# Where the input rows of a diagonal recurrence are rounded to f16: ScalarE or GpSimd

## The chip, the cores and the metric

The kernel runs on the 8 cores of one Trainium2 chip, each with its own images and with no exchange between them. The metric is the device time in microseconds of the slowest core. The engines are TensorE (PE; its weight loads are PEld), VectorE (DVE), ScalarE (ACT), GpSimd (POOL) and SyncE (SP).

## The reference

The network has four layers, each `x = x + layer(gn(x))` on 16 images of 64 channels and 56x56 pixels, where `gn` is a normalization over groups of two channels. L0 is an attention over pixels, L1 and L3 are deformable convolutions. The change lies in L2, a diagonal LSTM that runs once from the left and once on the mirrored image:

```python
xs = einsum('oc,bchw->bohw', w_i2s * mask, shift(x)) + b_i2s   # row h moved right by h columns
def step(carry, x_t):                                          # 56 + 56 - 1 = 111 diagonals
    h_prev, c = carry
    h_next = concatenate([h_prev[1:], zeros])
    s2s = h_prev @ k0.T + h_next @ k1.T + b_s2s
    i, f, g, o = split((x_t + s2s) @ w_ih.T + bias, 4)
    c = sigmoid(f) * c + sigmoid(i) * tanh(g)
    h_new = sigmoid(o) * tanh(c)
    return (h_new, c), h_new
```

## The kernel before, in words

A core owns two images and computes two more as a halo, since h_next reaches into the next image. Three stages follow one another: L0 and L1 for two pairs of images, the recurrence (`scan`, L1072), and L3 for the core's own pair. Each has a block of its own, in which the five engines run their instruction lists and wait for each other by semaphores only.

In the recurrence the 128 partitions are 64 channels of the left scan and 64 of the mirrored one. A column is one image row; there are at most 222 of them, and from the second step on one less in each. The products run in f16, with every f32 operand split into a high part (rounded to f16) and a low part (the rest). There are 111 steps, and one is a ring:

- TensorE: `state` (L1276) multiplies the parts of the last h by 128x128 weights, 24 products a step (L1281), onto what `inputs` (L1251) has put into PSUM a step ahead from the bias (L1266) and the input rows (L1270). `turn` (L1286) transposes the last h.
- ScalarE: four gates (L1330), then, when VectorE has made c, its tanh (L1333), then `keep` (L1318) copies the turned h (L1324) for SyncE to store.
- VectorE: i times g (L1417, and L1419 for the halo), f times c (L1423), their sum (L1426); after the tanh the high part of h (L1430), h in f32 (L1434), its low part (L1437).

Step t needs input row t, as long as t is below 56. The rows come in eight blocks of seven. VectorE normalizes a block (L1153, from L1149) into `normed`, which holds two blocks of four images; by `block_due` (L1158) it takes one image in each of the steps 7r-9 to 7r-6 for block r, from block 2 on, and block 1 in steps 0 to 2. Each row is then split: `high_row` (L1176) rounds it to f16 and `low_row` (L1182) subtracts that from the f32 row. Both write into `normed_parts`, sorted by diagonal, in two pieces of 4(56-h) and 4h columns for row h (`slots`, L1165), with a step of 448 bytes from pixel to pixel. ScalarE rounds (L1179): rows 0 to 3 ahead of the steps, then row t+4 at the end of its step t, behind tanh and `keep`. The subtraction (L1185) is VectorE's for rows 0 to 3 and GpSimd's from row 4 on; GpSimd waits for nothing but the rounding. After the rows GpSimd waits for the stored h of 96 steps and adds it to the images (`add_h`, L128: L133 and L138). TensorE waits in `inputs` for the row's two parts (L1258, L1259), VectorE before it overwrites half of `normed` (L1444, L1445).

Of the kernel before, what the change touches and what calls it, by code (L numbers as in the profile page):

```python
# [20 lines left out]
ACT = mybir.ActivationFunctionType  # L21
# [1050 lines left out]
def scan(nc, sem, PS, K, x2, x2_stats, hs, H_IMAGES, x2_own, wts, images):  # L1072
# [7 lines left out]
    with ExitStack() as ctx:  # L1080
# [3 lines left out]
        def sm(name):  # L1084
            return sem("l_" + name)
# [42 lines left out]

        zeroed = sm("zeroed"); x_loaded = [sm(f"x_loaded{r}") for r in range(BLOCKS)]; own_loaded = sm("own_loaded"); own_added = sm("own_added"); prep = sm("prep"); prep_mm = sm("prep_mm")
        own_dve = sm("own_dve"); moments_ready = sm("moments_ready"); group_mm = sm("group_mm"); var_ready = sm("var_ready")  # L1130
        std_ready = sm("std_ready"); normed = sm("normed"); high_ready = sm("high_ready"); low_ready = sm("low_ready")
        gate_mm = sm("gate_mm"); gate_ready = sm("gate_ready"); c_ready = sm("c_ready"); tanh_ready = sm("tanh_ready")
        h_high = sm("h_high"); h_whole = sm("h_whole"); h_low = sm("h_low"); h_kept = sm("h_kept"); h_turned = sm("h_turned")
        h_stored = [sm(f"h_stored{n}") for n in range(H_BUFS)]; h_loaded = [sm(f"h_loaded{n}") for n in range(len(LOADS))]
# [38 lines left out]
            row = h % BROWS * W  # L1173
            return G[:, h // BROWS % 2, :, row + px.start:row + px.stop]

        def high_row(act, h):  # L1176
            act.wait_ge(normed, images * (h // BROWS + 1))
            for px, out in slots(HIGH, h):
                ins = act.activation(out, row_of(h, px), ACT.Copy)  # L1179
            ins.then_inc(high_ready, 1)  # L1180

        def low_row(eng, h):  # L1182
            eng.wait_ge(high_ready, h + 1)
            for (px, out), (_, high) in zip(slots(LOW, h), slots(HIGH, h)):
                ins = eng.tensor_tensor(out, row_of(h, px), high, ALU.subtract)  # L1185
            ins.then_inc(low_ready, 1)

        @block.sync
        def _(sp):
# [28 lines left out]
        @block.gpsimd  # L1218
        def _(pool):
            pool.memset(HP[:, :, :, :], 0.0).then_inc(zeroed, 1)  # L1220
            pool.memset(A[:, :, :, :, :], 0.0).then_inc(zeroed, 1)
            pool.memset(BIAS[:, :], 0.0).then_inc(zeroed, 1)

            for h in range(AHEAD, H):
                low_row(pool, h)

            pool.wait_ge(own_loaded, 16 * OWN_IMAGES)
            for n in range(LOADS.index(MERGE_STEPS) + 1):
                pool.wait_ge(h_loaded[n], 16 * 2 * OWN_IMAGES)
            pool.wait_ge(own_added, add_h(pool, x2_own, H_IMAGES, 0, MERGED, own_added, 0))  # L1230

        @block.tensor
        def _(pe):

            pe.wait_ge(prep, 5)
            for n in range(3):
                pe.matmul(PS[:, 4 + n, 0:4 * C], L[:, n].rearrange("o a c -> o (a c)"), K.w_ihT[:, :], start=True, stop=True)
            for g in range(4):
                mm = pe.matmul(PS[:, 7, g:g + 1], WTD[:, g, :], BS[:, :], start=True, stop=True)
            mm.then_inc(prep_mm, 1)  # L1240

            pe.wait_ge(prep, 7)
            pe.transpose(PS[0:4, 0, 0:P], GBIAS[:, :], K.ident[:, :]).then_inc(prep_mm, 1)
            pe.wait_ge(moments_ready, 2)
            for a in (0, 1):
                mm = pe.matmul(PS[:, 7, 64 + 2 * PAIRS * a:64 + 2 * PAIRS * (a + 1)], K.image_mean[:, a, :],
                               MOM[:, :, :].rearrange("p i s -> p (i s)"), start=True, stop=True)
            mm.then_inc(group_mm, 1)
            pe.wait_ge(prep, 8)

            def inputs(t):  # L1251

                lo, hi = span(t)
                r0, r1 = rows(t)
                seen = -(-hi // H)
                if t < H:

                    pe.wait_ge(high_ready, t + 1)  # L1258
                    pe.wait_ge(low_ready, t + 1)  # L1259
                for q in range(4):  # L1260

                    back = t - 2 if q < 2 else t - 1
                    if back >= 0:
                        pe.wait_ge(gate_ready, 4 * back + q + 1)
                    wide = seen * H - lo
                    pe.matmul(gate_psum(t, q, lo, wide), BIAS[:, :], column_ap(PICK[:, :], q, [[0, wide]]),  # L1266
                              start=True, stop=False, skip_group_check=True)
                    out = column_ap(PS[:, bank(t, q), :], r0, [[H, seen], [1, r1 - r0]])
                    for w, x in PASSES:
                        mm = pe.matmul(out, A[:, 0, ORDER[q], w, :],  # L1270
                                       column_ap(GX[:, x, t % W, 0, :], r0, [[H, seen], [1, r1 - r0]]),
                                       start=False, stop=(t == 0 and (w, x) == PASSES[-1]), skip_group_check=True)
                    if t == 0:
                        mm.then_inc(gate_mm, 1)

            def state(t, q, part):  # L1276

                lo, hi = span(t)
                for n in (0, 1):
                    for w in ((HIGH, LOW) if part == HIGH else (HIGH,)):  # L1280
                        mm = pe.matmul(gate_psum(t, q, lo, hi - lo), A[:, 1 + n, ORDER[q], w, :],  # L1281
                                       HP[:, (t - 1) % 2, part, lo + n:hi + n], start=False, stop=(part == LOW and n == 1),
                                       skip_group_check=True)
                return mm

            def turn(t):  # L1286


                pe.wait_ge(h_whole, t + 1)
                if t >= 2:  # L1290
                    pe.wait_ge(h_kept, t - 1)
                pe.transpose(PS[0:OWN_COLS, TURN_BANK + t % 2, 0:P], H32[:, t % 2, 0:OWN_COLS], K.ident[:, :]).then_inc(h_turned, 1)

            inputs(0)
            for t in range(STEPS):
                if t:
                    pe.wait_ge(h_high, t)
                    state(t, 0, HIGH)
                    state(t, 1, HIGH)
                    pe.wait_ge(h_low, t)  # L1300
                    state(t, 0, LOW).then_inc(gate_mm, 1)
                    state(t, 1, LOW).then_inc(gate_mm, 1)
                    for q in (2, 3):
                        state(t, q, HIGH)
                        state(t, q, LOW).then_inc(gate_mm, 1)
                    turn(t - 1)
                if t + 1 < STEPS:
                    inputs(t + 1)
            turn(STEPS - 1)

        @block.scalar
        def _(act):
            act.wait_ge(var_ready, 1)
            act.activation(STD[:, :], NVAR[:, :], ACT.Sqrt, bias=K.gn_eps[:, :], scale=-1.0).then_inc(std_ready, 1)
            for h in range(AHEAD):
                high_row(act, h)

            def keep(t):  # L1318

# [6 lines left out]
            for t in range(STEPS):  # L1326
# [6 lines left out]
                act.activation(TC[:, lo:hi], CT[:, lo:hi], ACT.Tanh).then_inc(tanh_ready, 1)  # L1333
                if t:
                    keep(t - 1)
                if t + AHEAD < H:
                    high_row(act, t + AHEAD)
            keep(STEPS - 1)

        @block.vector  # L1340
        def _(v):
# [69 lines left out]
            for t in range(STEPS):  # L1411
# [27 lines left out]
                for r, i in block_due(t):  # L1439
                    if i == 0:  # L1440
                        v.wait_ge(x_loaded[r], 32)
                        if r >= 2:

                            v.wait_ge(high_ready, BROWS * (r - 1))  # L1444
                            v.wait_ge(low_ready, BROWS * (r - 1))  # L1445
                    normalize(v, r, i)


# [152 lines left out]
```

## Time and profile before

| what | value |
|---|---|
| median of 3 runs | 3049.07 us (3042.47 to 3065.02) |
| profiled execution | 3064.9 us |
| its span on the slowest core, core 3 | 3062.8 us |
| spans of the 8 cores | 2876.5 to 3062.8 us |
| busy share of the span, core 3 | PE 56%, PEld 26%, DVE 48%, ACT 29%, POOL 47% |
| the steps of the recurrence on core 3 | from about 1875 us to 2273 us |

The profile shows one execution on the slowest core. Times are microseconds from the start of its span, unless marked ns. A row of a timeline is one instruction, or several alike in sequence (x2), with its start and its length; in square brackets stands the idle time of its engine before it and what ended that. "L1417" is line 1417 of the kernel before; names such as `l_gates` are the recurrence's tiles. PEclk is the clock that was granted to TensorE, 1.00 being its upper level, 2.4 GHz, and 0.50 the lower one, 1.2 GHz. GpSimd's spans are rough.

### The profile page before, as it was taken

How to read it: one execution, taken by the hardware profiler on the slowest of the kernel's cores; microseconds unless marked ns; L12 is line 12 of the kernel's file. 1: busy time of each engine (PE TensorE's matmuls, PEld its weight loads, DVE VectorE, ACT ScalarE, POOL GpSimd, SP SyncE). 2: the span in 40 equal slices, each digit the busy share in tenths (PEclk: the TensorE clock that was granted, in tenths of full speed). 3: DMA queues.
4: the chain of work that ended last, by engine and by line, in shares of the span. 5: the costliest groups of instructions: out<-in, count | busy, mean ns of one | idle time of the engine just before them, and what ended most of it. 6: DMA issues, size and time to landing. Idle time of an engine off the chain costs nothing. (4 is left out here: it accounts for less than half of the span.)

```text
span 3062.8 us, 28374 instructions; the slowest of 8 cores (2876.5 to 3062.8 us)
## 1 busy us (share of the span) xinstructions
PE 1723.2 (56%) x9719; PEld 791.5 (26%) x9719; DVE 1464.7 (48%) x2298; ACT 887.8 (29%) x1787; POOL 1446.4 (47%) x1445
## 2 busy tenths in 40 slices
PE   5999975877877774333334125899843212431322
PEld 3222232222222231111111014788741001110111
DVE  4666643644454464344443336775553423542443
ACT  2544432654554451000000004775421000100000
POOL 0000025566656677777777751330024546675755
PEclk9999986987867885665666557999976555655655
DMA  2000033222222243233333225112123222222222
GB/s 69 1 1 1 1 109 102 82 76 90 92 64 87 87 125 127 91 97 96 97 96 96 91 78 115 28 29 43 32 40 106 78 65 82 87 90 74 91 72 78
DMA packets 160138, 227.12 MB, mean 74 GB/s; under 512 B 87006, under 2 KB 116126, under 8 KB 159358
## 3 DMA queue, kind: packets, MB, share of 16 engines
q0 software_dynamic: 63504, 173.49, 18.4%
q1 hardware_dynamic: 96494, 51.81, 7.0%
q8 instruction: 81, 1.33, 0.2%
q14 instruction: 59, 0.48, 0.1%
HBM read 195.77 MB, written 24.62 MB: 72 GB/s over the span
## 5 line engine op out<-in xcount | busy, mean ns | idle before, releaser
L446 POOL DMA_INDIRECT b_gathered<-table,b_iu x882 | 908.9, 1030 | 899.4 <-issue 614.7
L446 POOL DMA_INDIRECT d_gathered<-table,d_iu x441 | 444.1, 1007 | 316.4 <-issue 107.1
L955 DVE TENSOR_TENSOR b_gathered<-b_gathered,PS 128x2304 f32<-128x2304 f32 x98 | 250.0, 2551 | 340.8 <-DMA b_gathered<-table,b_iu 332.0
L745 ACT ACTIVATE b_weights<-PS 128x896 f32<-128x896 f32 (+1 forms) x350 | 315.1, 911 | 294.5 <-PE PS L560 249.2
L579 PE MATMUL PS<-b_weights,b_values 128*64 128x448 f32 (+1 forms) x1400 | 369.4, 613 | 35.0 <-issue 31.5
L607 PE MATMUL PS<-ident,b_sample 128*128 128x128 f32 (+1 forms) x490 | 105.5, 366 | 432.9 <-DVE b_sample L972 248.8
L607 PE MATMUL PS<-ident,d_sample 128*128 128x128 f32 (+1 forms) x245 | 56.0, 383 | 428.1 <-DVE d_sample L972 226.6
L759 ACT ACTIVATE b_sampleT<-PS 128x512 f32<-128x512 f32 x98 | 58.5, 597 | 736.3 <-PE PS L607 431.8
L1281 PE MATMUL PS<-l_h_parts,l_gate_weights 128*128 128x221 f16 (+62 forms) x2640 | 219.1, 240 | 63.4 <-DVE l_h_parts L1430 57.4
L1059 DVE TENSOR_TENSOR b_weights<-b_weights 128x896 f32<-128x896 f32 (+1 forms) x175 | 189.4, 1091 | 103.5 <-ACT b_weights L745 103.2
L556 PE MATMUL PS<-b_key,b_key_parts 128*128 128x448 f16 (+1 forms) x700 | 211.3, 387 | 48.3 <-ACT b_weights L745 29.0
L1281 PEld LDWEIGHTS PS<-l_h_parts,l_gate_weights 128*128 128x128 f16 x2640 | 188.9, 99 | 87.5 <-DVE l_h_parts L1430 74.1
L759 ACT ACTIVATE d_sampleT<-PS 128x512 f32<-128x512 f32 x49 | 29.3, 597 | 627.7 <-PE PS L607 278.6
L955 DVE TENSOR_TENSOR d_gathered<-d_gathered,PS 128x2304 f32<-128x2304 f32 x49 | 125.0, 2551 | 171.8 <-DMA d_gathered<-table,d_iu 170.2
L617 PE MATMUL PS<-b_sampleT,b_wk 128*64 128x448 f32 x280 | 165.0, 745 | 61.1 <-ACT b_sampleT L760 46.2
L607 PEld LDWEIGHTS PS<-ident,b_sample 128*128 128x128 f32 (+1 forms) x490 | 69.8, 176 | 498.8 <-DVE b_sample L972 271.3
L1330 ACT ACTIVATE l_gates<-PS 128x222 f32<-128x222 f32 (+63 forms) x444 | 125.8, 310 | 104.5 <-PE PS L1281 89.1
L607 PEld LDWEIGHTS PS<-ident,d_sample 128*128 128x128 f32 (+1 forms) x245 | 37.2, 186 | 454.7 <-issue 295.0
L460 PE MATMUL PS<-b_gp,b_ow 128*64 128x448 f32 x252 | 134.0, 693 | 20.7 <-ACT b_sampleT L760 17.5
L1185 POOL TENSOR_TENSOR l_normed_parts<-l_normed,l_normed_parts 128x208 f16<-128x208 f32 (+51 forms) x104 | 69.3, 812 | 160.6 <-ACT l_normed_parts L1179 160.6
L560 PE MATMUL PS<-b_values,b_key_parts 64*128 64x448 f16 (+1 forms) x700 | 136.8, 387 | 0.0
L962 DVE TENSOR_TENSOR b_gathered<-b_gathered 128x1152 f32<-128x1152 f32 x98 | 133.0, 1357 | 2.9
(226 smaller groups left out, 2313.4 us busy)
## 6 DMA issues: line engine op xcount, KB each, us to landing
b_gathered<-table,b_iu POOLq DMA_INDIRECT x882
d_gathered<-table,d_iu POOLq DMA_INDIRECT x441
l_x<-x SPq DMA_DIRECT2D x16, 392.0 KB, 12.8
hs<-l_hT SPq DMA_DIRECT2D x111, 56.0 KB, 1.6
h_images<-hs SPq DMA_DIRECT2D x24, 224.0 KB, 4.8
table<-b_gathered SPq DMA_DIRECT2D x26, 128.0 KB
table<-d_gathered SPq DMA_DIRECT2D x26, 128.0 KB, 2.0
b_x_att<-in_x_dram SPq DMA_DIRECT2D x2, 1568.0 KB, 6.6
```

The lines of the kernel that those rows point to most:

```text
L446: pool.indirect_dma_start(GB[:, g, k, :], None, tables[m], bass.IndirectOffsetOnAxis(ap=ix, axis=0), engine_sem=described).then_inc(gather ...
L460: mm = pe.matmul(PS[0:C, bank, 0:CH], OW[:, k, :], win, start=(k == 0), stop=(k == TAPS - 1), skip_group_check=True)
L556: pe.matmul(PS[0:keys(k), 2 * (k % S_BUFS) + a, 0:CH], STACKED[:, a, ks], TWICE[:, a, px], start=True, stop=False)
L560: mm = pe.matmul(PS[0:keys(k), 2 * (k % S_BUFS) + a, 0:CH], STACKED[HALF[a], a, ks], LOW[HALF[a], px], start=False, stop=True)
L579: mm = pe.matmul(PS[a * C:(a + 1) * C, 4, 0:CH], VT[0:n, k, a * C:(a + 1) * C], AW[0:n, k % A_BUFS, a, :], start=(k == 0), stop=(k == QT - 1),
L607: mm = pe.transpose(PS[0:n, 5, s * P:(s + 1) * P] if s < 4 else LAST_TURNED, S[:, t % 2, s * P:s * P + n], K.ident[:, :])
L617: mm = pe.matmul(PS[a * C:(a + 1) * C, 7, 0:CH], WK[rows, s, :], ST[rows, s, a * CH:(a + 1) * CH], start=(s == 0), stop=(s == 4), skip_gro ...
L745: act.activation(AW[0:n, k % A_BUFS], PS[0:n, 2 * (k % S_BUFS):2 * (k % S_BUFS) + 2, 0:CH], ACT.Relu).then_inc(relu_done, 1)
L955: v.tensor_tensor(g4, g4, w4, ALU.mult).then_inc(weighed, 1)
L962: v.tensor_tensor(gx[:, :, 0:P], gx[:, :, 0:P], gx[:, :, P:2 * P], ALU.add).then_inc(weighed, 1)
L1059: v.tensor_tensor(w, w, w, ALU.mult).then_inc(squared, 1)
L1281: mm = pe.matmul(gate_psum(t, q, lo, hi - lo), A[:, 1 + n, ORDER[q], w, :], HP[:, (t - 1) % 2, part, lo + n:hi + n], start=False, stop=(pa ...
```

## The change

From row 4 on GpSimd rounds the row itself (a `tensor_copy` into the f16 tile), right ahead of its subtraction. It waits for the row's block to be normalized, and its subtraction for its own copy. ScalarE keeps the rounding of rows 0 to 3 and issues none within the steps. The two semaphores of the rows are split into one for rows 0 to 3 and one for the others, so that each is raised by one engine alone; `wait_high` and `wait_low` choose between them.

```diff
--- before.py
+++ after.py
@@ -1128,7 +1128,7 @@
 
         zeroed = sm("zeroed"); x_loaded = [sm(f"x_loaded{r}") for r in range(BLOCKS)]; own_loaded = sm("own_loaded"); own_added = sm("own_added"); prep = sm("prep"); prep_mm = sm("prep_mm")
         own_dve = sm("own_dve"); moments_ready = sm("moments_ready"); group_mm = sm("group_mm"); var_ready = sm("var_ready")
-        std_ready = sm("std_ready"); normed = sm("normed"); high_ready = sm("high_ready"); low_ready = sm("low_ready")
+        std_ready = sm("std_ready"); normed = sm("normed"); first_high = sm("first_high"); first_low = sm("first_low"); high_ready = sm("high_ready"); low_ready = sm("low_ready")
         gate_mm = sm("gate_mm"); gate_ready = sm("gate_ready"); c_ready = sm("c_ready"); tanh_ready = sm("tanh_ready")
         h_high = sm("h_high"); h_whole = sm("h_whole"); h_low = sm("h_low"); h_kept = sm("h_kept"); h_turned = sm("h_turned")
         h_stored = [sm(f"h_stored{n}") for n in range(H_BUFS)]; h_loaded = [sm(f"h_loaded{n}") for n in range(len(LOADS))]
@@ -1173,17 +1173,24 @@
             row = h % BROWS * W
             return G[:, h // BROWS % 2, :, row + px.start:row + px.stop]
 
-        def high_row(act, h):
-            act.wait_ge(normed, images * (h // BROWS + 1))
-            for px, out in slots(HIGH, h):
-                ins = act.activation(out, row_of(h, px), ACT.Copy)
-            ins.then_inc(high_ready, 1)
+        def wait_low(eng, h):
+            if h < AHEAD:
+                eng.wait_ge(first_low, h + 1)
+            else:
+                eng.wait_ge(low_ready, h + 1 - AHEAD)
+
+        def wait_high(eng, h):
+
+            if h < AHEAD:
+                eng.wait_ge(first_high, h + 1)
+            else:
+                eng.wait_ge(high_ready, h + 1 - AHEAD)
 
         def low_row(eng, h):
-            eng.wait_ge(high_ready, h + 1)
+            wait_high(eng, h)
             for (px, out), (_, high) in zip(slots(LOW, h), slots(HIGH, h)):
                 ins = eng.tensor_tensor(out, row_of(h, px), high, ALU.subtract)
-            ins.then_inc(low_ready, 1)
+            ins.then_inc(first_low if h < AHEAD else low_ready, 1)
 
         @block.sync
         def _(sp):
@@ -1222,6 +1229,10 @@
             pool.memset(BIAS[:, :], 0.0).then_inc(zeroed, 1)
 
             for h in range(AHEAD, H):
+                pool.wait_ge(normed, images * (h // BROWS + 1))
+                for px, out in slots(HIGH, h):
+                    ins = pool.tensor_copy(out, row_of(h, px))
+                ins.then_inc(high_ready, 1)
                 low_row(pool, h)
 
             pool.wait_ge(own_loaded, 16 * OWN_IMAGES)
@@ -1255,8 +1266,8 @@
                 seen = -(-hi // H)
                 if t < H:
 
-                    pe.wait_ge(high_ready, t + 1)
-                    pe.wait_ge(low_ready, t + 1)
+                    wait_high(pe, t)
+                    wait_low(pe, t)
                 for q in range(4):
 
                     back = t - 2 if q < 2 else t - 1
@@ -1313,7 +1324,10 @@
             act.wait_ge(var_ready, 1)
             act.activation(STD[:, :], NVAR[:, :], ACT.Sqrt, bias=K.gn_eps[:, :], scale=-1.0).then_inc(std_ready, 1)
             for h in range(AHEAD):
-                high_row(act, h)
+                act.wait_ge(normed, images * (h // BROWS + 1))
+                for px, out in slots(HIGH, h):
+                    ins = act.activation(out, row_of(h, px), ACT.Copy)
+                ins.then_inc(first_high, 1)
 
             def keep(t):
 
@@ -1333,8 +1347,6 @@
                 act.activation(TC[:, lo:hi], CT[:, lo:hi], ACT.Tanh).then_inc(tanh_ready, 1)
                 if t:
                     keep(t - 1)
-                if t + AHEAD < H:
-                    high_row(act, t + AHEAD)
             keep(STEPS - 1)
 
         @block.vector
@@ -1441,8 +1453,8 @@
                         v.wait_ge(x_loaded[r], 32)
                         if r >= 2:
 
-                            v.wait_ge(high_ready, BROWS * (r - 1))
-                            v.wait_ge(low_ready, BROWS * (r - 1))
+                            wait_high(v, BROWS * (r - 1) - 1)
+                            wait_low(v, BROWS * (r - 1) - 1)
                     normalize(v, r, i)
 
 
```

## Rows read from the trace of the kernel before

**Rows 1.** Spans and mean granted clock of the cores.
```profile
core 3: 3062.8 us, clock 0.741
```

**Rows 2.** Groups by line, 1888.6 to 2079 us: busy, mean ns | idle before.
```profile
L1185 POOL TENSOR_TENSOR l_normed_parts<-l_normed,l_normed_parts 128x200 f16<-128x200 f32 (+49 forms) x100 | 66.6, 809 | 124.1 <-ACT l_normed_parts L1179 124.1
L1179 ACT ACTIVATE l_normed_parts<-l_normed 128x200 f16<-128x200 f32 (+49 forms) x100 | 65.3, 870 | 0.0
L1330 ACT ACTIVATE l_gates<-PS 128x219 f32<-128x219 f32 (+49 forms) x200 | 61.3, 332 | 21.5 <-PE PS L1281 12.5
...
L1417 DVE TENSOR_TENSOR l_gates<-l_gates 128x112 f32<-128x112 f32 x50 | 18.6, 371 | 26.4 <-ACT l_gates L1330 25.6
```

**Rows 3.** Timeline, one step with rows: start, length, instruction [idle before].
```profile
1943.62 0.37 DVE L1430 TENSOR_TENSOR l_h_parts<-l_tanh_c,l_gates 128x206 f16<-128x206 f32 x1 [0.44 <-ACT l_tanh_c L1333]
1943.65 1.31 ACT L1179 ACTIVATE l_normed_parts<-l_normed 128x144 f16<-128x144 f32 x2
1943.91 0.37 DVE L1434 TENSOR_TENSOR l_h<-l_tanh_c,l_gates 128x206 f32<-128x206 f32 x1
...
1944.32 0.38 DVE L1437 TENSOR_TENSOR l_h_parts<-l_h,l_h_parts 128x206 f16<-128x206 f32 x1
1945.04 1.30 POOL L1185 TENSOR_TENSOR l_normed_parts<-l_normed,l_normed_parts 128x144 f16<-128x144 f32 x2 [2.54 <-ACT l_normed_parts L1179]
1945.15 1.05 ACT L1330 ACTIVATE l_gates<-PS 128x205 f32<-128x205 f32 x3 [0.19 <-PE PS L1281]
...
1945.76 0.33 DVE L1417 TENSOR_TENSOR l_gates<-l_gates 128x112 f32<-128x112 f32 x1 [1.07 <-ACT l_gates L1330]
```

**Rows 4.** Timeline of the last step with rows and the first without.
```profile
2076.43 1.34 ACT L1330 ACTIVATE l_gates<-PS 128x170 f32<-128x170 f32 x4
...
2076.70 1.29 POOL L1185 TENSOR_TENSOR l_normed_parts<-l_normed,l_normed_parts 128x220 f16<-128x220 f32 x1
...
2076.97 0.62 DVE L1417 TENSOR_TENSOR l_gates<-l_gates 128x112 f32<-128x112 f32 x1 [0.96 <-ACT l_gates L1330]
...
2080.18 1.34 ACT L1330 ACTIVATE l_gates<-PS 128x169 f32<-128x169 f32 x4 [1.24 <-PE PS L1281]
...
2080.73 0.27 DVE L1417 TENSOR_TENSOR l_gates<-l_gates 128x112 f32<-128x112 f32 x1 [0.96 <-ACT l_gates L1330]
```

**Rows 5.** Timeline of GpSimd's additions and the VectorE instructions beside them.
```profile
2228.95 6.17 POOL L133 TENSOR_TENSOR x_own<-x_own,h_images 128x2296 f32<-128x2296 f32 x1 [150.96 <-DMA h_images<-hs]
...
2229.02 6.24 DVE L1437 TENSOR_TENSOR l_h_parts<-l_h,l_h_parts 128x123 f16<-128x123 f32 x1
...
2235.20 6.10 POOL L138 TENSOR_TENSOR x_own<-x_own,h_images 128x2296 f32<-128x2296 f32 x1
...
2236.25 5.18 DVE L1417 TENSOR_TENSOR l_gates<-l_gates 128x112 f32<-128x112 f32 x1 [0.99 <-ACT l_gates L1330]
```

**Rows 6.** Timeline: writers of 220 columns, a memset; L1185 by source.
```profile
2075.19 1.28 ACT L1179 ACTIVATE l_normed_parts<-l_normed 128x220 f16<-128x220 f32 x1
...
1871.75 1.26 DVE L1185 TENSOR_TENSOR l_normed_parts<-l_normed,l_normed_parts 128x220 f16<-128x220 f32 x1
...
1845.34 2.65 POOL L1221 MEMSET l_gate_weights<- 128x3072 f16 x1
...
L1185 POOL TENSOR_TENSOR l_normed_parts<-l_normed,l_normed_parts x104: 220/830/1342, 1880.3 to 2076.7; 128x208 f16<-128x208 f32 x2, 128x16 f16<-128x16 f32 x2, 128x204 f16<-128x204 f32 x2, 128x20 f16<-128x20 f32 x2
```

**Rows 7.** Groups by line, 2079 to 2228 us, steps without rows.
```profile
L1417 DVE TENSOR_TENSOR l_gates<-l_gates 128x112 f32<-128x112 f32 x47 | 12.9, 275 | 42.5 <-ACT l_gates L1330 42.5
```

**Rows 8.** Timeline of VectorE at the start of the recurrence.
```profile
1870.64 4.61 DVE L1185 TENSOR_TENSOR l_normed_parts<-l_normed,l_normed_parts 128x224 f16<-128x224 f32 x7 [1.39 <-ACT l_normed_parts L1179]
1877.31 0.28 DVE L1417 TENSOR_TENSOR l_gates<-l_gates 128x112 f32<-128x112 f32 x1 [2.07 <-ACT l_gates L1330]
```

**Rows 9.** Windows: busy us (instructions) of PE, PEld, DVE, ACT, POOL, then PEclk.
```profile
2242.00:2250.00 8.00, 6.77 (x82) 6.53 (x82) 3.82 (x17) 3.44 (x14) 0.00 (x0) 0.59 0.07 14
2250.00:2270.00 20.00, 15.29 (x287) 13.97 (x287) 11.19 (x49) 9.73 (x42) 0.00 (x0) 1.00 0.20 41
```

## The prediction, made before the change was built

> **What bounds the kernel now.** I read the spans of the cores first: the slowest, core 3, takes 3062.8 us, and its profiled execution 3064.9 us [rows 1]. All that the change touches lies in the recurrence, so the second view is the groups by line over its steps 2 to 51, from 1888.6 to 2079 us, with what ended each engine's idle time [rows 2]. L1417 stands there 50 times in 190.4 us, so a step takes 3.81 us. A step is a ring: the gates (L1330) start when TensorE has their sums, VectorE makes the new c (L1417, L1419, L1423, L1426), ScalarE takes tanh (L1333), VectorE makes h (L1430, L1434, L1437), TensorE multiplies. ScalarE's rounding (L1179) costs 65.3 us there, but ScalarE still waits 12.5 us in 66 pieces for TensorE before its gates [rows 2].
>
> The timeline of one step shows the order [rows 3]. ScalarE rounds a row after the tanh, from 1943.65 to 1944.96, and then sits idle for 0.19 us until TensorE delivers the first gate at 1945.15. So the rounding lies wholly under TensorE's products. GpSimd subtracts behind it, 1945.04 to 1946.34, mostly in the stretch from the end of L1437 (1944.70) to the start of L1417 (1945.76), where VectorE at most normalizes.
>
> It does not fit quite. In the last step with rows L1417 takes 0.62 us, in the next one 0.27 us; they start 0.54 and 0.55 us after the first gate, so ScalarE is not the cause [rows 4]. GpSimd's 220-column subtraction ran from 2076.70 to 2077.99, across the long one. The reason is plainest at the end of the recurrence: GpSimd's addition of 2228.95 to 2235.12 keeps L1437 from 2229.02 to 2235.26, the one of 2235.20 to 2241.30 keeps L1417 until 2241.43 [rows 5]. VectorE's instruction with two tile inputs waits for the whole of GpSimd's, and needs 0.13 to 0.14 us after it.
>
> The Trainium skill, SBUF — State Buffer, section Who interferes with whom, says that a VectorE instruction with two SBUF inputs contends with a GpSimd instruction that reads SBUF, and that the second to issue blocks fully. The trace agrees: 6.24 us for an L1437 that took 0.38 us in the step of rows 3, on more columns.
>
> **The change part by part.**
>
> ScalarE loses 104 roundings (two for each of rows 4 to 55). They don't hold the gates, except at the very end: the rounding that began at 2075.19 ended at 2076.47, as the first gate started (2076.43) [rows 4, 6]. A few such steps at under 0.1 us: 0 to 1 us gained, taken as 0.
>
> GpSimd gains 104 copies. No GpSimd copy stands in the trace. Nearest is ScalarE's rounding into the same tile, one input: 1.28 us for 220 columns; GpSimd's subtraction into it takes 1.29 us and VectorE's 1.26 us [rows 4, 6]. Three engines with one or two inputs agree, so the scattered f16 writing seems to set the pace. I take the subtraction's price: about 1.31 us for the two pieces of a row [rows 3]. The low bound is GpSimd's memset, 2.65 us for 3072 columns [rows 6], which is 0.2 us a row, with two starts of some 0.1 us 0.4 us.
>
> A row then costs GpSimd 2.62 us, and the 7 rows of a block 18.4 us. Seven steps last 26.7 us, so GpSimd keeps up.
>
> The moved wait: GpSimd no longer waits for ScalarE's row, only for the block to be normalized, and that is done in one go: by L1158 block r is complete after step 7r-6, and its first row is needed in step 7r-1. GpSimd will take the seven rows without pause, a few steps early, then idle until the next block. Behind its wait stand only later rows and the addition after step 95. TensorE's wait for a row and VectorE's wait before it overwrites a half of the tile (rows of block r-2, due by step 7r-9, done by about 7r-15) have steps to spare: 0.
>
> The cost is the port. Today the subtraction has one fixed place in the step; tomorrow GpSimd is at work through all of it for several steps in seven. VectorE issues seven two-input instructions in a step, in two bursts. The subtraction's pieces run from 0.22 us (4 columns) to 1.34 us [rows 6], so 5 ns a column over 0.2 us of start; L1417 of rows 4 was through at 2077.59, 0.4 us before the piece's recorded end, so I count the columns alone as holding the port: 0.56 us for the average piece of 112. The first of a burst meets a piece under way and waits about 0.35 us. A later one waits for a whole piece, if GpSimd gets in between. I worked through one step with pieces of 148 and 76 columns (0.73 and 0.38 us), where GpSimd enters wherever a piece is waiting, and VectorE passes free in the pause between the copies and the subtraction that waits for them. L1417 waits 0.4 us for the rest of a large copy, L1419 0.25 for the small one, L1423 passes in the pause, L1426 waits 0.4 for the large subtraction that began under L1423; L1430, L1434 and L1437 wait 0.3, 0.3 and 0.4. That is 2.0 us, and a busy step takes 3.8 + 2.0 = 5.8 us. GpSimd itself waits for VectorE some 0.6 us of that (four turns of 0.14), so it does 5.2/2.62 = 2.0 rows, and a block fills 3.5 busy steps. 3.5 x 2.0 = 7.0 us a block, with seven blocks (rows 7 to 55) 49 us. Bounds: 0 (VectorE always wins) and a whole piece before each of seven, 3.9 us in 2.7 steps of seven blocks, 73 us.
>
> What the old place cost goes: L1417 takes 0.371 us on average beside the subtraction and 0.275 us after it [rows 2, 7], 50 x 0.096 = 4.8 us.
>
> The start: rows 4 to 6 now run on GpSimd beside VectorE's seven subtractions of rows 0 to 3 (1870.64 to 1875.25), while step 0's L1417 comes at 1877.31 [rows 8]. The 2.06 us between hide most of the wait: 0 to 3 us, taken as 1.
>
> Sum: 49 + 1 - 4.8 = 45 us. Nothing after the recurrence hides it, as the next layer starts from it. 3064.9 + 45 = 3110 for the profiled execution; the median shown is 15.8 us lower, so 3049 + 45 = 3094 us.
>
> **Rivals.**
>
> Faster or the same. VectorE's requests always go first and GpSimd's early rows fall into the gaps; L1417 loses its stall, and ScalarE's queue its 1.31 us. Place: the two idle stretches of VectorE in a step, 0.44 us (L1426 to L1430) and about 1.06 us (L1437 to L1417) [rows 3]. Price: -4.8 us, 3044 us; it decides if GpSimd's 2.62 us can be split so that no piece is under way when a burst starts. Against it: nothing holds GpSimd back then, and in both cases of rows 5 VectorE did not win. If ScalarE's rounding were what makes the steps with rows longer, its end would give 0.35 us (0.62 less 0.27) in up to 50 steps, 17 us; the equal starts in rows 4 speak against that.
>
> Only pauses let GpSimd in. Back-to-back instructions of VectorE keep the port; GpSimd enters before L1417, L1426, L1430 and L1437. 2 x 0.35 + 2 x 0.3 = 1.3 us a step; 1.7 rows a step, 4.1 busy steps: 37 us, net +33, 3082 us. For it: such instructions overlap by some 0.1 us in the records, as L1430 and L1434 in rows 3. Nothing in the trace decides.
>
> Cheap copies. They run near the memset's pace, 0.4 us a row. A row is 1.7 us, a step loses 1.4 us, 2.6 busy steps a block: 25 us, net +21, 3070 us. Against it: ScalarE's one-input rounding at the same pace as the two-input subtractions. The Trainium skill, GPSIMD Engine Reference, section Engine selection, calls one-input work on GpSimd roughly line-rate, and two-input work about twice slower than VectorE; that would be this case. The rows hold the writing for the limit.
>
> The clock falls. In the 8 us after the long additions, with TensorE idle before, the granted clock was 0.59, against 1.00 in undisturbed steps [rows 9]. VectorE issues 17 instructions in the 8 us of the one stretch and 49 in the 20 us of the other; at seven a step these are steps of 3.3 and 2.9 us, 0.4 us apart. For 25 busy steps that is +10, net +55, 3104 us. For it: TensorE stands idle 2 us more in a busy step. Against it: the pauses are 1 us, not 6.
>
> **How the numbers follow.** My forecast has 0.42, pauses only 0.18, cheap copies 0.17 (with them a port that copies don't hold), the clock 0.13, faster or the same 0.10. A measurement tells about 1% from no change, 30 us. Slower by more: the forecast, the clock, and most of pauses only, 0.68. Within: 0.29. Faster by more: 0.03, since even the rival gives 5 us. The range leaves out the rival's end and the upper bound with a slow clock: 3057 to 3129 us.
>
> **What would show it.** Right: in steps 3 to 52 L1417, L1430 and L1437 have means well over 0.37 us, L1423 and L1426 too; steps come in groups of seven with three or four long ones; GpSimd's copies of 220 columns take some 1.3 us, its idle time is one piece per block; ScalarE waits longer before its gates. Wrong: VectorE's means as before beside a busy GpSimd (the port is not the price), long waits of TensorE for rows (GpSimd is late), or copies of 0.2 us.

## The result, and the profile after

The change makes the kernel slower, as forecast, but not by the amount forecast. The slowest core took 3170.38 us (median of 4 runs, 3102.91 to 3412.42) against 3057.05 us before (4 runs, 3042.47 to 3188.26). Over the runs classed as fast alone the ratio is 1.0278 with a 95% interval of 1.0155 to 1.04, so whether the kernel is more than 2% slower stays open. The forecast was 3094 us, 3057 to 3129. These whole times can't be read as the price of the change without one look at the cores: in each profile of this case cores of one die reach the recurrence late, in the first stages, which the change does not touch, and the slowest core is one of these.

Spans and clocks of the cores in the profiled execution after:

```profile
core 1: 2903.4 us, clock 0.772
...
core 5: 3101.1 us, clock 0.751
...
die 0 (median of its cores): 2914.9 us, clock 0.770
die 1 (median of its cores): 3032.1 us, clock 0.758
```

Core 5, the slowest, made its first h 1938.1 us after its start, core 1 at 1775.5 us. On core 3 of the profile before it came at 1879.0 us. So the slowest cores of the two profiles, 38.3 us apart, differ by 59.1 us ahead of the recurrence and by 43.8 us the other way behind it (from the start of the last h to the end 746.2 us against 790.0); both are larger than what lies between. What the change does itself is the same on all eight cores. From the start of h (L1430, now L1442) in step 2 to that in step 52 it took 213.7 us on core 5 and 213.7 to 214.4 us on all cores, against 190.1 us on core 3 before and 190.1 to 190.3 us on every core of that profile with a granted clock of 1.00 in these steps. Steps 52 to 99 took 149.8 us against 149.7 us. So the change costs 23.6 us, which is 0.8% of 3049 us. The dies that are not late say the same: a median of 2914.9 us here, of 2890.3 us before, 24.6 us apart. The forecast of 45 us was nearly twice too much for the recurrence; the whole time went past it for another reason.

The groups by line in steps 2 to 51 on core 5, to be read against [rows 2] (busy us, mean ns | idle before). L1442, L1446 and L1449 are L1430, L1434 and L1437 of before, L1429 and L1435 are L1417 and L1423, L1344 is L1330:

```profile
L1234 POOL CAST l_normed_parts<-l_normed 128x196 f16<-128x196 f32 (+48 forms) x98 | 73.7, 972 | 80.0 <-DVE l_normed L1153 80.0
L1192 POOL TENSOR_TENSOR l_normed_parts<-l_normed,l_normed_parts 128x196 f16<-128x196 f32 (+48 forms) x98 | 67.4, 829 | 3.9
L1344 ACT ACTIVATE l_gates<-PS 128x219 f32<-128x219 f32 (+49 forms) x200 | 61.4, 332 | 96.5 <-PE PS L1292 89.6
...
L1446 DVE TENSOR_TENSOR l_h<-l_tanh_c,l_gates 128x220 f32<-128x220 f32 (+49 forms) x50 | 23.7, 473 | 0.0
L1435 DVE TENSOR_TENSOR l_c<-l_c,l_gates 128x219 f32<-128x219 f32 (+49 forms) x50 | 23.5, 470 | 0.3 <-ACT l_gates L1344 0.3
L1442 DVE TENSOR_TENSOR l_h_parts<-l_tanh_c,l_gates 128x220 f16<-128x220 f32 (+50 forms) x51 | 22.8, 447 | 22.2 <-ACT l_tanh_c L1347 22.2
L1449 DVE TENSOR_TENSOR l_h_parts<-l_h,l_h_parts 128x220 f16<-128x220 f32 (+49 forms) x50 | 22.0, 440 | 1.7
...
L1429 DVE TENSOR_TENSOR l_gates<-l_gates 128x112 f32<-128x112 f32 x50 | 17.7, 353 | 26.2 <-ACT l_gates L1344 25.4
```

ScalarE's rounding is gone, and its idle time before the gates rose from 12.5 to 89.6 us: the 65 us that it was freed of became waiting. VectorE's instructions grew: its busy time in these steps is 161.82 us (the window on the clock below) against 138.28 us before, 23.5 us more, which is the whole loss. The same window of the kernel before, core 3 (busy us of PE, PEld, DVE, ACT, POOL, then the granted clock):

```profile
1888.68:2078.81 190.13, 166.78 (x2050) 155.53 (x2050) 138.28 (x400) 147.99 (x401) 66.55 (x100) 1.00 0.16 31
```

The second product of the h burst (L1446) takes 473 ns on average, L1435 470, L1442 447, L1449 440; before, L1434 and L1430 took 0.37 us in the step of [rows 3]. Only L1429 is shorter than the old L1417, 353 against 371 ns. GpSimd waits 80 us for blocks to be normalized, so it does run ahead and then pause. One thing to note for later: 98 copies of 972 ns would be 95.3 us, but they cover only 73.7 us, since a GpSimd copy begins in the records before the one ahead of it has ended.

The timeline around one such beginning, core 5 (start, length, instruction, idle before):

```profile
2031.53 0.37 DVE L1442 TENSOR_TENSOR l_h_parts<-l_tanh_c,l_gates 128x201 f16<-128x201 f32 x1 [0.44 <-ACT l_tanh_c L1347]
...
2035.31 0.37 DVE L1442 TENSOR_TENSOR l_h_parts<-l_tanh_c,l_gates 128x200 f16<-128x200 f32 x1 [0.43 <-ACT l_tanh_c L1347]
...
2037.50 1.39 POOL L1234 CAST l_normed_parts<-l_normed 128x112 f16<-128x112 f32 x2 [10.96 <-DVE l_normed L1153]
...
2038.98 1.30 POOL L1192 TENSOR_TENSOR l_normed_parts<-l_normed,l_normed_parts 128x112 f16<-128x112 f32 x2
...
2039.24 0.43 DVE L1442 TENSOR_TENSOR l_h_parts<-l_tanh_c,l_gates 128x199 f16<-128x199 f32 x1 [0.44 <-ACT l_tanh_c L1347]
2039.59 0.64 DVE L1446 TENSOR_TENSOR l_h<-l_tanh_c,l_gates 128x199 f32<-128x199 f32 x1
...
2039.95 1.44 POOL L1234 CAST l_normed_parts<-l_normed 128x108 f16<-128x108 f32 x2
2040.26 0.37 DVE L1449 TENSOR_TENSOR l_h_parts<-l_h,l_h_parts 128x199 f16<-128x199 f32 x1
...
2041.47 1.30 POOL L1192 TENSOR_TENSOR l_normed_parts<-l_normed,l_normed_parts 128x108 f16<-128x108 f32 x2
2041.66 0.41 DVE L1429 TENSOR_TENSOR l_gates<-l_gates 128x112 f32<-128x112 f32 x1 [1.03 <-ACT l_gates L1344]
...
2041.99 0.54 DVE L1431 SCALAR_TENSOR_TENSOR l_gates<-l_gates,halo_real 128x86 f32<-128x86 f32 x1
...
2042.45 0.42 DVE L1435 TENSOR_TENSOR l_c<-l_c,l_gates 128x198 f32<-128x198 f32 x1
...
2042.91 0.48 DVE L1438 TENSOR_TENSOR l_c<-l_c,l_gates 128x198 f32<-128x198 f32 x1
```

The step without GpSimd lasts 3.78 us from h to h (2031.53 to 2035.31), the next, in which GpSimd begins, 3.93 us. Then GpSimd works through, one row in about 2.5 us (copies at 2037.50 and 2039.95), and the step from 2039.24 lasts until 2043.83, 4.59 us. L1446 is held to 0.64 us beside the subtraction that ends at 2040.28; L1449 beside the copies of 2039.95 is not held at all; L1431 takes 0.54 us and ends 0.24 us before the subtraction of 2041.47 does. That is the first sign of what was mis-sized: VectorE gets through before GpSimd's pieces are over.

The clock over these steps (busy us of PE, PEld, DVE, ACT, POOL, then the granted clock), against [rows 9]:

```profile
1947.80:2161.70 213.90, 171.57 (x2048) 156.10 (x2049) 161.82 (x401) 88.09 (x302) 124.28 (x196) 0.99 0.15 28
```

It stayed at its upper level, 0.99 in the mean against 1.00 before, so the rival of a falling clock is out.

### The profile page after: what moved, and what is told of

It is laid out like the page before. It is cut to its first block and busy times, and to the rows that moved or that the text cites. A ratio compares the mean times of both kernels' runs of the same rounds, so it can differ in the third digit from the quotient of the medians.

```text
span 3101.1 us, 28374 instructions; the slowest of 8 cores (2903.4 to 3101.1 us)
## 1 busy us (share of the span) xinstructions
PE 1662.8 (54%) x9719; PEld 775.3 (25%) x9719; DVE 1488.5 (48%) x2298; ACT 824.6 (27%) x1683; POOL 1504.2 (49%) x1549
## 5 line engine op out<-in xcount | busy, mean ns | idle before, releaser
L446 POOL DMA_INDIRECT b_gathered<-table,b_iu x882 | 898.8, 1019 | 974.3 <-issue 620.8
L579 PE MATMUL PS<-b_weights,b_values 128*64 128x448 f32 (+1 forms) x1400 | 350.6, 587 | 46.2 <-issue 24.8
L607 PE MATMUL PS<-ident,b_sample 128*128 128x128 f32 (+1 forms) x490 | 98.4, 347 | 407.5 <-DVE b_sample L972 190.9
L556 PE MATMUL PS<-b_key,b_key_parts 128*128 128x448 f16 (+1 forms) x700 | 202.9, 373 | 82.9 <-ACT b_weights L745 64.9
L1344 ACT ACTIVATE l_gates<-PS 128x222 f32<-128x222 f32 (+63 forms) x444 | 125.9, 310 | 181.6 <-PE PS L1292 168.4
L460 PE MATMUL PS<-b_gp,b_ow 128*64 128x448 f32 x252 | 120.3, 633 | 30.6 <-issue 27.4
L750 ACT ACTIVATE b_weights<-b_weights 128x896 f32<-128x896 f32 (+1 forms) x133 | 126.4, 950 | 4.2
```

The lines of the kernel that those rows point to most:

```text
L446: pool.indirect_dma_start(GB[:, g, k, :], None, tables[m], bass.IndirectOffsetOnAxis(ap=ix, axis=0), engine_sem=described).then_inc(gather ...
L460: mm = pe.matmul(PS[0:C, bank, 0:CH], OW[:, k, :], win, start=(k == 0), stop=(k == TAPS - 1), skip_group_check=True)
L556: pe.matmul(PS[0:keys(k), 2 * (k % S_BUFS) + a, 0:CH], STACKED[:, a, ks], TWICE[:, a, px], start=True, stop=False)
L579: mm = pe.matmul(PS[a * C:(a + 1) * C, 4, 0:CH], VT[0:n, k, a * C:(a + 1) * C], AW[0:n, k % A_BUFS, a, :], start=(k == 0), stop=(k == QT - 1),
L607: mm = pe.transpose(PS[0:n, 5, s * P:(s + 1) * P] if s < 4 else LAST_TURNED, S[:, t % 2, s * P:s * P + n], K.ident[:, :])
```

## The experiments

All are compared by one number, the time from the start of h in step 2 to its start in step 52 on a core with a granted clock of 0.98 to 1.00 there; it agrees within 1.7 us from core to core, and the changed kernel, the only one profiled twice, gave 213.7 to 214.4 and 213.6 to 214.4 us. "Port" stands for what VectorE's two-input instructions and GpSimd's contend for in [rows 5]. "Base" is what it takes without any of GpSimd's row work. A line of "..." leaves out unchanged code.

**The changed kernel again.** No edit.

> The changed kernel once more, timed. From the first h product (L1442) of step 2 to that of step 52 it took 213.7 us on an undisturbed core against 190.1 us before, 23.6 us more, and nothing else differed by more than 0.6 us. Theory: these 23.6 us are all that the change costs, so the ratio of undisturbed runs is near 1.008 and the 50 steps take 213.7 us again. Rival: the change also slows the stages around the recurrence, so the ratio stays near 1.028 and the undisturbed cores are 80 us longer than before.

Measured: 213.6 to 214.4 us on all cores. The whole times were 3198 us (median of 5) and 3157 us for the kernel before (median of 7, 3012.75 to 3200.37) on that chip: the spread hides one per cent. Two things settle it: the 50 steps take the same again, and on the die that is not late the median of the cores was 2914 to 2923 us in the five runs against 2889 to 2900 us in the seven of before, some 21 us more and not 80. Whether the change has a part in how late the other die comes is not shown; kernels without GpSimd's row work have late cores too (first h at 2002.5 us on the slowest core of the one without the subtraction, below).

**Copies alone.** The base of 185.3 us was still an assumption here.

```diff
                 ins.then_inc(high_ready, 1)
-                low_row(pool, h)
+                pool.sem_inc(low_ready, 1)
```

> GpSimd makes the copies of rows 4 to 55 as in the changed kernel, and no subtraction; the low parts of these rows are left out (zeros set ahead of the steps). Without any work of GpSimd the 50 steps would take 190.1 less 4.8 = 185.3 us. Theory: a copy frees the port some 100 columns before its end, so that pieces of up to 130 columns hold VectorE up hardly at all and only the larger ones do: 188 to 194 us. Rival: a copy holds the port like a subtraction, column for column, so it carries half of the 28 us that the changed kernel loses against 185.3: 197 to 201 us. Second rival: a copy with one input does not hold the port: 185 to 187 us.

Measured: 193.0 us. Two places of the timeline, core 1, show why so little (14 copies are the seven rows of a block):

```profile
1891.70 8.05 POOL L1235 CAST l_normed_parts<-l_normed 128x112 f16<-128x112 f32 x14 [19.06 <-DVE l_normed L1153]
...
1893.43 0.37 DVE L1443 TENSOR_TENSOR l_h_parts<-l_tanh_c,l_gates 128x199 f16<-128x199 f32 x1 [0.43 <-ACT l_tanh_c L1348]
1893.71 0.36 DVE L1447 TENSOR_TENSOR l_h<-l_tanh_c,l_gates 128x199 f32<-128x199 f32 x1
1894.11 0.37 DVE L1450 TENSOR_TENSOR l_h_parts<-l_h,l_h_parts 128x199 f16<-128x199 f32 x1
...
1971.50 8.12 POOL L1235 CAST l_normed_parts<-l_normed 128x28 f16<-128x28 f32 x14 [18.65 <-DVE l_normed L1153]
...
1978.32 0.79 DVE L1450 TENSOR_TENSOR l_h_parts<-l_h,l_h_parts 128x177 f16<-128x177 f32 x1
```

The seven rows take 8.05 and 8.12 us, 1.15 us each. In the first of the two (rows 28 to 34) the pieces have 88 to 136 columns, and the h burst at 1893.43 to 1894.48 passes through the middle of them unhindered, at 0.37, 0.36 and 0.37 us. In the last block one piece has up to 220 columns, and L1450 (the old L1437) is held to 0.79 us; but it ends at 1979.11, 0.51 us before the copy does (1979.62). A copy lets go of the port well ahead of its recorded end, so the small ones hold VectorE little: step by step against the kernel without rows, below, the first of these blocks costs 0.6 us and the last 1.6 us. Both rivals fall.

**Subtractions alone, without ScalarE's pace.**

```diff
+            eng.wait_ge(normed, images * (h // BROWS + 1))
+            for px, out in slots(LOW, h):
+                ins = eng.tensor_tensor(out, row_of(h, px), row_of(h, px), ALU.subtract)
```

> ScalarE rounds the rows in the steps as before; GpSimd subtracts without waiting for it, seven rows of a block on end. So that it needs nothing of ScalarE, it subtracts the f32 row from itself; the low parts of rows 4 to 55 are left out by that. Theory (the place in the step decides, not the added copies): VectorE is held up in all of its seven instructions in two steps of seven, 198 to 206 us for the 50 steps against 190.1 before, though GpSimd does not one instruction more than there. Rival (only the added work counts): 188 to 192 us.

Measured: 196.8 us, a little under the 198 to 206 us expected, but far above the rival's. GpSimd does exactly as many instructions as before, without one copy, and the steps take 6.7 us more than before. The place costs that, and more with the real kind of reading: 11 us by the run further down that reads the scattered tile.

**The subtraction held to a place, copies behind it.**

```diff
                 ins.then_inc(high_ready, 1)
+                if h > AHEAD:
+                    pool.wait_ge(h_low, h - 3)
                 low_row(pool, h)
```

> The changed kernel, with GpSimd's subtraction of row h held until VectorE has ended the low part of h in step h-4; the copy of the next row runs behind it. All work of the changed kernel, one row a step, in a fixed place. Theory (place): the subtraction lies mostly in VectorE's idle stretch and the copy over the first burst, so a step loses at most one wait of 0.1 to 0.5 us: 190 to 202 us for the 50 steps. Rival (amount): GpSimd works 2.5 us in every step, so as many VectorE instructions meet it: 210 us or more.

Measured: 197.4 to 198.6 us, inside the theory's range. With every instruction of the change, 15 us of its loss are gone.

**No subtraction, and then no rows at all.**

```diff
-                low_row(pool, h)
+                pool.wait_ge(high_ready, h + 1)
+                pool.sem_inc(low_ready, 1)
```

> The kernel before without GpSimd's subtraction of rows 4 to 55 (their low parts are left out, zeros set ahead of the steps); ScalarE rounds in the steps as before. It sets the base of all the others. Theory (ScalarE's rounding costs nothing, L1417's stall is all that the rows cost there): the 50 steps take 190.1 less 4.8 = 185.3 us. Rival (ScalarE's rounding holds the ring too): 188 us or more, and then part of the idle steps' gain in the changed kernel came from ScalarE.

Measured: 186.4 us, between the two, so it did not say whether the last microsecond was ScalarE's. The second kernel takes ScalarE's rounding out as well:

```diff
                 if t + AHEAD < H:
-                    high_row(act, t + AHEAD)
+                    act.wait_ge(normed, images * ((t + AHEAD) // BROWS + 1))
+                    act.sem_inc(high_ready, 1)
```

> No row is rounded or subtracted in the steps, neither by ScalarE nor by GpSimd (rows 4 to 55 are left out, both parts are zeros); VectorE normalizes as before. Without the subtraction alone the 50 steps took 186.4 us. Theory (ScalarE's rounding is hidden, as its 104 roundings were priced at 0 to 1 us): 185.4 to 186.4 us. Rival (freeing ScalarE is worth something): 184 us or less.

Measured: 186.4 us, the same to 0.1 us. ScalarE's rounding costs nothing, not even in the last steps. The base is 186.4 us, and the old subtraction cost 190.1 less 186.4 = 3.7 us. VectorE's instructions in this kernel, steps 2 to 51 on core 5, are its undisturbed lengths (L1421 is L1417 of before, then L1423 for L1419, L1427 for L1423, L1430 for L1426, L1434, L1438 and L1441 for L1430, L1434 and L1437):

```profile
L1434 DVE TENSOR_TENSOR l_h_parts<-l_tanh_c,l_gates 128x220 f16<-128x220 f32 (+50 forms) x51 | 18.5, 363 | 22.0 <-ACT l_tanh_c L1336 22.0
L1441 DVE TENSOR_TENSOR l_h_parts<-l_h,l_h_parts 128x220 f16<-128x220 f32 (+49 forms) x50 | 18.2, 364 | 1.7
L1430 DVE TENSOR_TENSOR l_c<-l_c,l_gates 128x219 f32<-128x219 f32 (+49 forms) x50 | 18.1, 362 | 1.7
L1427 DVE TENSOR_TENSOR l_c<-l_c,l_gates 128x219 f32<-128x219 f32 (+49 forms) x50 | 18.0, 360 | 0.0
L1438 DVE TENSOR_TENSOR l_h<-l_tanh_c,l_gates 128x220 f32<-128x220 f32 (+49 forms) x50 | 17.8, 356 | 0.0
L1423 DVE SCALAR_TENSOR_TENSOR l_gates<-l_gates,halo_real 128x107 f32<-128x107 f32 (+49 forms) x50 | 14.9, 299 | 0.0
L1421 DVE TENSOR_TENSOR l_gates<-l_gates 128x112 f32<-128x112 f32 x50 | 13.8, 276 | 26.4 <-ACT l_gates L1333 25.6
```

**Subtractions with the real kind of reading.** As the earlier one, but:

```diff
-                ins = eng.tensor_tensor(out, row_of(h, px), row_of(h, px), ALU.subtract)
+                ins = eng.tensor_tensor(out, row_of(h, px), out, ALU.subtract)
```

> As the run with subtractions alone, but the second input is the scattered f16 slot itself (zeros) in place of the f32 row, so the reading is that of the real subtraction; the low parts of rows 4 to 55 come out wrong by that. Copies alone took 193.0 us and subtractions of an f32 row from itself 196.8 us, 7.7 and 11.5 us over 185.3, together 19.2, where the changed kernel loses 28.4. Theory A: the real subtraction keeps the port longer, since its scattered input is read at the pace of the writing, and carries the missing 9 us: 203 to 207 us. Theory B: the 9 us come from copies and subtractions together (GpSimd is at work in more of the steps): 195 to 199 us.

Measured: 200.7 to 202.4 us, between the ranges of the two theories and in neither. Over the base of 186.4 us it is 14.7 us (201.1), 4.3 more than with the f32 input twice. With the copies' 6.6 us that makes 21.3 of the 27.3 us that the changed kernel loses; the other 6 us come only when both run on end. How these 6 us arise in detail was not settled.

**Copies into a flat tile.**

```diff
-                low_row(pool, h)
+                for px, out in slots(HIGH, h):
+                    ins = pool.tensor_copy(FLAT[:, h % 4, :, px], row_of(h, px))
```

> GpSimd makes the same copies without pause, but into a small flat f16 tile, row after row, and no subtraction (low parts of rows 4 to 55 are left out); ScalarE rounds as before. Theory (the scattered f16 writing sets the pace of 4.9 ns a column): a row of 224 columns falls from 1.40 to 1.55 us to under 0.7 us, and the 50 steps take 185 to 189 us. Rival (GpSimd's copy is that slow by itself): 1.3 us or more a row, and about 193 us as with the scattered copies.

Measured: 188.5 us, and seven rows take 4.05 us, 0.58 us each against 1.15 us into the scattered tile:

```profile
1882.69 4.05 POOL L1231 CAST l_flat<-l_normed 128x112 f16<-128x112 f32 x14 [22.69 <-DVE l_normed L1154]
```

So half of a copy's price is the scattered writing, as supposed, and half is GpSimd's own.

**The subtraction of before, started earlier.**

```diff
             for h in range(AHEAD, H):
+                pool.wait_ge(h_low, h - 2)
                 low_row(pool, h)
```

> The kernel before with one wait more: GpSimd's subtraction of row h starts when VectorE has ended the low part of h in step h-3, not when ScalarE has rounded the row a step earlier. ScalarE and VectorE do what they did. It starts some 0.35 us earlier in the idle stretch of VectorE. Theory (a subtraction frees the port about 0.4 us before its end): it lets go before L1417 in nearly all steps, and the 50 steps take 185.3 to 187.5 us, 3 to 5 us less than before; too little for the whole time to show. Rival (the port is kept until the recorded end): L1417 still waits 0.2 us and more in all steps: 190 us or more.

Measured: 186.4 us, the base: nothing is left of the old stall. One of the last rows on core 5, and L1418 (the old L1417) over the 50 steps:

```profile
1969.92 1.25 POOL L1185 TENSOR_TENSOR l_normed_parts<-l_normed,l_normed_parts 128x212 f16<-128x212 f32 x1
...
1970.63 0.27 DVE L1418 TENSOR_TENSOR l_gates<-l_gates 128x112 f32<-128x112 f32 x1 [0.97 <-ACT l_gates L1331]
...
L1418 DVE TENSOR_TENSOR l_gates<-l_gates 128x112 f32<-128x112 f32 x50 | 13.8, 276 | 26.5 <-ACT l_gates L1331 25.7
```

The subtraction of 212 columns ends at 1971.17; L1418 runs beside it from 1970.63 to 1970.90 at its undisturbed 0.27 us. So 0.71 us after it began the subtraction no longer holds the port, 0.54 us ahead of its recorded end. This is the fastest version of all, 3.7 us under the kernel before and 27.3 us under the changed one in the recurrence. In whole time it was 0.9834 of the kernel before, with an interval of 0.9603 to 1.0064: a gain of 0.1% cannot show there, and none is claimed.

**Both halves of the change, each in its place.**

```diff
                 pool.wait_ge(normed, images * (h // BROWS + 1))
+                pool.wait_ge(c_ready, h - AHEAD + 1)
...
                 ins.then_inc(high_ready, 1)
+                pool.wait_ge(h_low, h - AHEAD + 1)
                 low_row(pool, h)
```

> The changed kernel with two waits more: GpSimd's copies of row t+4 wait for c of step t (the end of L1426 of before), its subtraction for the low part of h of step t (the end of L1437). All the work of the change, ScalarE free, each half of GpSimd's work in an idle stretch of VectorE. Without GpSimd's work the 50 steps took 186.4 us, with it running free 213.7 us, with the subtraction alone held to its place 198 us. Theory (place, and a copy that frees the port some 0.7 us before its end): 186 to 190 us. Rival (as many microseconds of GpSimd's work cost as much wherever they lie): 198 us or more.

Measured: 191.5 us, 1.5 us over the range, but nowhere near the rival: 22 of the 27.3 us lost are back with no less work on GpSimd. It is still no gain on the kernel before (190.1 us), since ScalarE's freedom is worth nothing.

**Pieces cut in two.**

```diff
-                if w0 < w1:
+                for w0, w1 in ((w0, (w0 + w1) // 2), ((w0 + w1) // 2, w1)):
+                    if w0 < w1:
```

> The changed kernel with each piece of a row cut in two, so four copies and four subtractions of at most 112 columns, on all engines that use the slots (ScalarE and VectorE for rows 0 to 3 too). Theory (a piece keeps the port until a fixed time before its end, which is 140 columns for a copy and 80 for a subtraction): pieces of up to 112 columns hold it little, and the 50 steps fall from 213.7 to 196 to 206 us, in spite of the starts added. Rival (pieces on end share one backlog of writes, so a cut frees nothing): 212 to 220 us.

Measured: 199.0 to 200.2 us. The same columns in twice the instructions lose 13 us instead of 27. This is in the theory's range and rules the rival out, but it does not show the early release by itself: a port kept to the end of each piece would also be free sooner with shorter pieces.

## Why the prediction came out as it did

- **ScalarE's 104 roundings, priced at 0.** Right: without them, and without the subtraction, the steps took 186.4 us as with them.
- **A row on GpSimd, 2.62 us, paced by scattered writing.** Nearly right: about 2.5 us, by the copies' starts above. The price of a copy was right in size, though only half of its reason was: a row's copies cost 1.15 us into the scattered tile and 0.58 us into the flat one. The 0.4 us of the rival was too low for either; of its two starts of 0.1 us no row shows the size.
- **The bursts of busy steps, 3.5 in a block of seven.** Right in number, in part by luck. Step by step against the kernel without rows, 25 of the 50 steps were longer by over 0.3 us; forecast were 24.5. But the forecast had steps of 5.8 us with 2.0 rows in each, 2.9 us a row; the steps were near 4.8 us and a row 2.5 us, and the two errors cancel.
- **The wait of a busy step, 2.0 us.** This is the step that failed. The 25 busy steps cost 26.1 us together, 1.04 us each, and up to 1.9 us where one piece is near 200 columns. In the block of rows 35 to 41, which has the worked pieces of 148 and 76 columns, the three busy steps lost 0.8 to 1.0 us. The gain in mean length over the kernel without rows, divided over the busy steps, against the waits of the worked step:

  | instruction (line of before) | forecast, us | measured, us |
  |---|---|---|
  | L1417 | 0.4 | 0.15 |
  | L1419 | 0.25 | 0.09 |
  | L1423 | 0 | 0.22 |
  | L1426 | 0.4 | 0.05 |
  | L1430 | 0.3 | 0.17 |
  | L1434 | 0.3 | 0.23 |
  | L1437 | 0.4 | 0.15 |

  The waits are spread over all seven, L1423 included, and each other one is smaller than forecast. The text took "the columns alone as holding the port: 0.56 us for the average piece". The runs showed that copies of 88 to 136 columns hold VectorE up by 0.6 us in a whole block, that VectorE is through 0.51 us before a large copy's recorded end and 0.05 to 0.4 us before a subtraction's, and that a subtraction of 212 columns has let go after 0.71 of its 1.25 us. The hint stood in the prediction: L1417 of [rows 4] was through at 2077.59, and it takes 0.27 us when nothing holds it, so the piece begun at 2076.70 had let go by 2077.32, after 0.62 us. The columns alone, 220 at 5 ns, would have kept it 1.1 us.
- **The place of the old subtraction, 4.8 us given back.** It was 3.7 us. The mean of L1417 alone counts some that was made good behind it: L1419 and L1423 were 7 and 8 ns shorter in the kernel before (292 and 352 ns) than in the one without rows, 0.75 us of the 1.1 in 50 steps.
- **The start, 1 us.** It was 0.1 us: from the first normalization to the first h 14.65 us against 14.56.
- **The sum.** 26.1 and 1.2 us in other steps, less 3.7, is 23.6 us against 45. The direction was right for the reason given, GpSimd holding VectorE up at other places of the step.
- **The rivals.** Place decides, as forecast: the same work lost 27.3 us free and 5.1 us in its place. "Pauses only" has it that back-to-back instructions keep the port; but L1446 is held right behind L1442 in the timeline above, so GpSimd does get in between. Cheap copies came nearest in number, 21 us, and half in mechanism: the copies were not short, but they held the port for a short time.
- **The time in microseconds.** This is the second step that failed: "A measurement tells about 1% from no change, 30 us". The three runs shown with the kernel before spread over 23 us; the four of the changed kernel spread over 310 us, and 3170 us lies above the range of 3057 to 3129. The range was for the change alone and left no room for the slowest core's late start of the recurrence, 163 us behind another core of the same profile. What makes that die late stays open.

The Trainium skill, SBUF — State Buffer, section SBUF: two separate sides, says that of a VectorE instruction with two SBUF inputs and a GpSimd one the first to start keeps the shared pair of ports for the whole instruction. Here the measurement differs in the end of that time, if the recorded end is taken for it: L1450 was through 0.51 us before the copy that held it. With contiguous f32 writes the two lie closer: L1437 of [rows 5] was through 0.14 us after the addition's end, and a step earlier it took 0.29 us undisturbed, so it had the port some 0.15 us before that end.

```profile
2226.06 0.29 DVE L1437 TENSOR_TENSOR l_h_parts<-l_h,l_h_parts 128x124 f16<-128x124 f32 x1
```

GpSimd's own next copy also begins before the recorded end of the last, as noted above, so the recorded end need not be the end of the reading. That writes which lag behind the reads are the reason is argued, not shown.

## What to carry to other kernels

An engine that shares a port with the one on the critical ring should be held to the stretch in which that one is idle: one wait on the right semaphore was worth 15 us of the changed kernel's 50 steps and two were worth 22; freeing GpSimd to run ahead had cost 27. Before work is moved off an engine, ask whether that engine was late at all: ScalarE waited for TensorE before and after. Ask of a helper's recorded time how much of it holds the other engine, and read that from the length of the instruction that was held. And where whole times spread by several per cent, compare the stage that was changed, core by core.

## What the hardware showed beyond that

Writing 220 columns into the scattered f16 tile took 1.26 to 1.29 us on VectorE, ScalarE and GpSimd alike. That the scattered writing is half of a copy's price is shown for GpSimd, whose copy fell from 1.15 to 0.58 us a row when it wrote flat; VectorE's 206 columns of L1430, which go into a flat f16 tile, take 0.37 us [rows 3]. And cutting GpSimd's instructions in two made the changed kernel's 50 steps shorter, 199.0 to 200.2 us against 213.7.
